# Masks in quarters of the array, a scale and a bias moved into weights, the Newton step on VectorE, and a new order of the work

## What was changed

- The mask matmuls of a score step: four of 64 rows by 64 columns of the array in place of two of 128 by 128, each writing 64 rows of one bank from 64 rows of the mask table.
- The norm's gain is multiplied into w1 in the setup, and the norm's bias goes through w1 into the first bias (`gather_biases`, `move_biases`, once). The turned norm is then copied once to float16 by ScalarE, and VectorE takes the low half from the PSUM bank, where it read a second, float32 copy before. The bank is released by VectorE.
- The second bias is the 86th row of the last chunk of w2, with a row of the hidden tile held at 64; GpSimd's addition of it is gone.
- The Newton step is three operations on VectorE (`norms`) in place of four on GpSimd.
- All planned times are new, with a list of sequence starts for each of four stages in place of one list, and so the order on every engine and the use of the banks are new.

```diff
     later = np.tile(np.concatenate([before, own], 1), (2, 1))
     first = later.copy()
-    first[:WIN, :WIN] = MASKED
+    first[:, :WIN] = MASKED
     put("mask_first", np.tile(first, (1, 4)))
...
-STARTS = [-1084, 13059, 27198, 41340, 55477, 69615, 83756, 97894, 112036, 126177, 140319, 154457, 168599, 182734, 196875, 211009]
+STARTS = {
+    "linear": [-10877, 93245, 193849, 294643, 395489, 496304, 597070, 697903, 798642, 899461, 1000205, 1101000, 1201877, 1302654, 1403567, 1504184],
+    0: [-7628, 92970, 193861, 294732, 395483, 496057, 597050, 697884, 798497, 899369, 1000177, 1100890, 1201889, 1302681, 1403404, 1504014],
+    1: [-7880, 92984, 193831, 294616, 395412, 496200, 596971, 697775, 798692, 899345, 1000258, 1101069, 1201836, 1302526, 1403172, 1503311],
+    "out": [-7556, 95787, 195639, 294289, 393491, 495804, 597541, 697313, 801391, 897651, 1003508, 1104805, 1204391, 1318933, 1401893, 1540071],
+}
...
+        "ss": [[138161, 145656, 153349, 163630], [291226, 299828, 305836, 317616]],
+        "norms": [[142121, 149610, 158617, 170367], [296900, 302830, 314298, 318430]],
+        "rope": [[140005, 147600, 156721, 163873], [293371, 302710, 308797, 318170]],
...
-        "norms": [[18318, 19562, 20652, 21694], [38807, 39374, 40127, 43031]],
...
-        "b2": [[30481], [52376]],
...
+def stage_of(kind, l):
+    return "linear" if kind in LINEAR else "out" if kind in OUT else l
...
-                for n, start in enumerate(STARTS):
+                for n, start in enumerate(STARTS[stage_of(kind, l)]):
...
-            "o": [(act_o, 1)], "wo": [(dve_wo, 1)], "sh": [(dve_sh, 1)], "h2t": [(act_h2t, 2)],
+            "o": [(act_o, 1)], "wo": [(dve_wo, 1)], "sh": [(dve_sh, 1)], "h2t": [(dve_h2t, 1)],
...
-                    sp.dma_start(b2_rows[:, l, :], b2[l:l + 1, :].to_broadcast([P, D])).then_inc(done, 16)
+                    sp.dma_start(w2_sb[HID - 256:HID - 255, l, 2, :], b2[l:l + 1, :]).then_inc(done, 16)
...
+                def gather_biases(to):
+
+                    pe.wait_ge(loaded[1], 16 * LOADS[1])
+                    for l in range(DEPTH):
+                        for half in range(2):
+                            for c, (at, n) in enumerate(HID_CHUNKS):
+                                col, w_at = 3 * D + 2 * (6 * l + 3 * half + c), half * HID + at
+                                pe.matmul(to[0:n, col:col + 2], whole_w1[l][:, w_at:w_at + n], ln_cols[:, l, :],
+                                          start=True, stop=True)
+
                 def aqkv(st, banks):
 
                     to = take(banks, 0)
                     pe.wait_ge(*act_yt.at(st))
+                    if st.name() == BIASES_WITH:
+                        gather_biases(to)
                     pe.matmul(to[:, 0:3 * D], y_cols[:, st.j * P:(st.j + 1) * P], w_la[:, :],
                               start=True, stop=True).then_inc(pe_aqkv.of(st), 1)
...
-                    for half in range(2):
-                        pe.matmul(to[half][:, :], ident_h[:, :], mask_h[:, min(j, 1), :], start=True, stop=False,
-                                  skip_group_check=True)
+                    for w in range(2):
+                        for half in range(2):
+                            rows = slice(half * DH, (half + 1) * DH)
+                            pe.matmul(to[half][w * WIN:(w + 1) * WIN, :], ident_h[rows, rows],
+                                      mask_h[rows, min(2 * j + w, 1), :], start=True, stop=False, skip_group_check=True)
...
-                                           w2_sb[0:n, st.l, c, :], start=(c == 0), stop=(c == 2))
+                            rows = slice(0, n + 1 if c == 2 else n)
+                            mm = pe.matmul(to[:, j * D:(j + 1) * D], hidden[rows, c, j * P:(j + 1) * P],
+                                           w2_sb[rows, st.l, c, :], start=(c == 0), stop=(c == 2))
                     mm.then_inc(pe_w2.of(st), 1)
 
...
-                    for to in (h2_cols[:, 0, :], h2_whole):
-                        act.activation(to, bank[b[0]][:, :], ACT.Identity, bias=ln_cols[:, st.l, 1:2],
-                                       scale=ln_cols[:, st.l, 0:1]).then_inc(act_h2t.of(st), 1)
+                    copy(h2_cols[:, 0, :], bank[b[0]][:, :]).then_inc(act_h2t.of(st), 1)
...
+                    gain = ln_cols[:, l, 0:1]
+                    act.activation(gain, gain, ACT.Copy, scale=W_SCALE).then_inc(gains, 1)
                     for whole, halves in ((whole_wqkv[l], wqkv_sb[:, l, :, :]), (whole_w1[l], w1_sb[:, l, :, :])):
-                        act.activation(halves[:, 0, :], whole, ACT.Copy, scale=W_SCALE).then_inc(halved, 1)
+                        if whole is whole_wqkv[l]:
+                            act.activation(halves[:, 0, :], whole, ACT.Copy, scale=W_SCALE).then_inc(halved, 1)
+                        else:
+                            act.wait_ge(gains, l + 1)
+                            act.activation(halves[:, 0, :], whole, ACT.Identity,
+                                           scale=gain).then_inc(halved, 1)
 
...
+                def norms(st, b):
+
+                    l, a = st.l, st.j % 2
+                    y, t, r = qk_guess[l][:, a, :], qk_step[l][:, a, :], qk_rnorm[l][:, a, :]
+                    dve.wait_ge(*act_guess.at(st))
+                    dve.tensor_tensor(t, y, y, ALU.mult).then_inc(dve_rnorm.of(st), 1)
+                    dve.wait_ge(*dve_rnorm.at(st, 1))
+                    dve.scalar_tensor_tensor(out=t, in0=t, scalar=-0.5, in1=qk_ss[l][:, a, :], op0=ALU.mult,
+                                             op1=ALU.mult).then_inc(dve_rnorm.of(st), 1)
+                    dve.wait_ge(*dve_rnorm.at(st, 2))
+                    dve.wait_ge(*pool_qk.at(st, back=2))
+                    dve.scalar_tensor_tensor(out=r, in0=t, scalar=1.5, in1=y, op0=ALU.add,
+                                             op1=ALU.mult).then_inc(dve_rnorm.of(st), 1)
 
...
-                    dve.tensor_tensor(h2_cols[:, 1, :], h2_whole, h2_cols[:, 0, :],
+                    dve.tensor_tensor(h2_cols[:, 1, :], bank[b[0]][:, :], h2_cols[:, 0, :],
...
-                    dve.wait_ge(*pool_b2.at(st))
...
-                        of = b1_cols[0:n, l, 0, c:c + 1]
-                        dve.tensor_scalar(of, of, W_SCALE, None, ALU.mult).then_inc(ready[l], 1)
-                    for n, (whole, halves) in enumerate(((whole_wqkv[l], wqkv_sb[:, l, :, :]),
-                                                         (whole_w1[l], w1_sb[:, l, :, :]))):
+                    gain = ln_cols[:, l, 0:1]
+                    dve.wait_ge(gains, l + 1)
+                    for n, (whole, halves, by) in enumerate(((whole_wqkv[l], wqkv_sb[:, l, :, :], W_SCALE),
+                                                             (whole_w1[l], w1_sb[:, l, :, :], gain))):
                         dve.wait_ge(halved, 2 * l + n + 1)
-                        dve.scalar_tensor_tensor(out=halves[:, 1, :], in0=whole, scalar=W_SCALE, in1=halves[:, 0, :],
+                        dve.scalar_tensor_tensor(out=halves[:, 1, :], in0=whole, scalar=by, in1=halves[:, 0, :],
                                                  op0=ALU.mult, op1=ALU.subtract).then_inc(ready[l], 1)
+                    if l == 0:
+                        dve.wait_ge(ready[l], 2)
+                        dve.memset(hidden[DH:P, 2, :], W_SCALE).then_inc(ready[l], 1)
+
+                def move_biases(of):
+
+                    for l in range(DEPTH):
+                        for half in range(2):
+                            for c, (_, n) in enumerate(HID_CHUNKS):
+                                at = 3 * D + 2 * (6 * l + 3 * half + c) + 1
+                                to = b1_cols[0:n, l, half, c:c + 1]
+                                dve.tensor_scalar(to, of[0:n, at:at + 1], to, 1.0 if half else W_SCALE, ALU.add,
+                                                  ALU.mult).then_inc(biases_ready, 1)
 
                 def turn_tables(l):
                     for w, (names, by) in enumerate(((("q_cos", "q_sin"), QK_SCALE), (("k_cos", "k_sin"), 1.0))):
...
-                def norms(st):
-
-                    l, a = st.l, st.j % 2
-                    y, t = qk_guess[l][:, a, :], qk_step[l][:, a, :]
-                    pool.wait_ge(*act_guess.at(st))
-                    pool.tensor_tensor(t, y, y, ALU.mult).then_inc(pool_rnorm.of(st), 1)
-                    pool.wait_ge(*pool_rnorm.at(st, 1))
-                    pool.tensor_tensor(t, t, qk_ss[l][:, a, :], ALU.mult).then_inc(pool_rnorm.of(st), 1)
-                    pool.wait_ge(*pool_rnorm.at(st, 2))
-                    pool.tensor_scalar(t, t, -0.5, 1.5, ALU.mult, ALU.add).then_inc(pool_rnorm.of(st), 1)
-                    pool.wait_ge(*pool_rnorm.at(st, 3))
-                    pool.wait_ge(*pool_qk.at(st, back=2))
-                    pool.tensor_tensor(qk_rnorm[l][:, a, :], y, t, ALU.mult).then_inc(pool_rnorm.of(st), 1)
...
-                def bias(st):
-
```

(134 more changed lines are left out.)

27 lines of the change are left out of this document (8 added, 19 removed), and 32 rows, old and new, of tables (HOLD, TIMES).

## The program it belongs to

```python
x = x + layernorm(linear_attention(layernorm(x)))     # 16 heads of 8, causal, elu(x)+1, Wo
y = layernorm(x)
for l in range(2):
    h = shift_token(y)                                # second half of the channels one row later
    q, k, v = split(h @ wqkv[l])                      # 8 heads of 64
    q, k = l2norm(q) * q_scale[l], l2norm(k) * k_scale[l]
    q, k = rotary_xpos(q, k)
    sim = 8.0 * q @ k.T                               # windows of 64, each sees itself and the one before
    sim = where((i < j) | (i > j + 64) | (j == -1), -max, sim)
    y = y + (softmax(sim) @ v) @ wo[l]
    h = shift_token(y)
    h = (h - mean(h)) / sqrt(var(h) + 1e-5) * ln_g[l] + ln_b[l]
    a, g = split(h @ w1[l] + b1[l])                   # 341 each
    y = y + (a * gelu(g)) @ w2[l] + b2[l]
out = x + layernorm(y)
```

## Baseline

| what | value |
|---|---|
| time, median of 3 runs | 1745.91 us (1745.42 to 1746.58) |
| the profiled execution: its time, its span | 1746.58 us, 1746.6 us |
| TensorE (PE) busy | 1575.0 us, 90% |
| VectorE (DVE) busy | 1375.7 us, 79% |
| ScalarE (ACT) busy | 1383.1 us, 79% |
| GpSimd (POOL) busy | 1292.7 us, 74% |
| chain of waits that ended last, by engine | PE 38%, ACT 27%, POOL 14%, issue 10%, DVE 10% |
| mean granted TensorE clock | 0.977 |

### Its profile

The page is one execution under the profiler, slowest core; times in us unless marked ns, Lnnn a source line. Parts: engine busy times, 40 slices in busy tenths (PEclk is TensorE's granted clock), DMA queues, the critical chain, the costliest instruction groups (busy, mean ns, idle before and its releaser), DMA issues.

```text
span 1746.6 us, 50872 instructions
## 1 busy us (share of the span) xinstructions
PE 1575.0 (90%) x17892; PEld 1110.9 (64%) x18020; DVE 1375.7 (79%) x3503; ACT 1383.1 (79%) x4309; POOL 1292.7 (74%) x1717
## 2 busy tenths in 40 slices
PE   4687999999999999999999999999999999998874
PEld 2364666767666676766766676676667666666643
DVE  4667778788888878888888888888897888877462
ACT  3366688897989888798888879798888879888773
POOL 2465778788777878878787887778788777778562
PEclk8798999999999999999999999999999999999997
DMA  4010111011011101101110101111110111111101
GB/s 129 7 29 7 35 23 35 11 29 40 21 35 35 35 17 31 39 22 33 35 35 17 44 26 26 29 35 35 31 37 19 26 29 35 29 35 29 29 23 31
DMA packets 58135, 54.51 MB, mean 31 GB/s; under 512 B 7538, under 2 KB 42780, under 8 KB 57756
## 3 DMA queue, kind: packets, MB, share of 16 engines
q1 hardware_dynamic: 57884, 51.25, 11.6%
HBM read 13.48 MB, written 8.39 MB: 13 GB/s over the span
## 4 chain that ended last, share of the span: by engine, by line
PE 38%; ACT 27%; POOL 14%; issue 10%; DVE 10%; DMA 0%; POOLq 0%; SPq 0%; ACTq 0%; DVEq 0%
ACT probs L928 8%; PE bank L690 5%; POOL qk_rows L1341 5%; POOL qk_rows L1338 5%; PE bank L717 4%; PE bank L641 4%; DVE room L1106 3%; PE bank L785 3%; PE bank L745 3%; PE bank L702 3%; PE bank L657 3%; PE bank L756 3%; PE bank L729 3%; ACT probs_t L819 3%; ACT h_cols L819 2%
## 5 line engine op out<-in xcount | busy, mean ns | idle before, releaser
L928 ACT ACTIVATE probs<-bank,s_low 128x128 f32<-128x128 f32 x1024 | 361.2, 395 | 20.3 <-DVE s_low L1154 19.7
L1338 POOL TENSOR_TENSOR qk_rows<-qk_rows,qk_tmp 128x512 f32<-128x512 f32 x256 | 332.8, 1300 | 8.6 <-DVE qk_tmp L1142 8.5
L1351 POOL TENSOR_TENSOR probs<-probs,s_rden 128x512 f32<-128x512 f32 x256 | 265.1, 1057 | 61.8 <-DVE s_rden L1163 61.8
L690 PE MATMUL bank<-wqkv_sb,h_cols 128*128 128x512 f16 x1152 | 277.6, 386 | 20.7 <-DVE h_cols L1117 14.9
L1341 POOL TENSOR_TENSOR qk_rows<-qk_rows,qk_rnorm 128x512 f32<-128x512 f32 x256 | 271.3, 1060 | 20.1
L928 ACT ACTIVATION_READ_ACCUMULATOR probs<-bank,s_low 128x1 f32 x1024 | 240.8, 235 | 0.0
L690 PEld LDWEIGHTS bank<-wqkv_sb,h_cols 128*128 128x128 f16 x1152 | 105.7, 99 | 167.6 <-issue 38.3
L819 ACT ACTIVATE probs_t<-bank 128x512 f32<-128x512 f32 x256 | 143.8, 620 | 63.9 <-PE bank L729 62.7
L1139 DVE TENSOR_TENSOR qk_rows<-bank,rope 128x512 f32<-128x512 f32 x256 | 174.9, 683 | 13.2 <-POOL qk_rows L1341 13.1
L1125 DVE TENSOR_REDUCE qk_sum<-qk_sq 128x16 f32<-128x1024 f32 x128 | 154.1, 1204 | 34.0 <-ACT qk_sq L887 33.7
L1106 DVE TENSOR_TENSOR room<-bank,const 128x512 f32<-128x512 f32 x256 | 158.6, 680 | 26.2 <-PE bank L641 26.2
(11 more groups left out here) (154 smaller groups left out, 3654.9 us busy)
## 6 DMA issues: line engine op xcount, KB each, us to landing
v_even<-v_rows SPq DMA_DIRECT2D x224, 128.0 KB, 2.3
x_in<-in_L_attn_x SPq DMA_DIRECT2D x16, 256.0 KB, 3.1
kept_rows<-x_in SPq DMA_DIRECT2D x16, 256.0 KB, 2.7
x_back<-kept_rows SPq DMA_DIRECT2D x16, 256.0 KB, 2.9
out<-x_back SPq DMA_DIRECT2D x16, 256.0 KB, 2.8
qk_rows<-in_constants SPq DMA_DIRECT2D x1, 1024.0 KB
hidden<-in_L_ffn_wqkv SPq DMA_DIRECT2D x1, 768.0 KB
qk_rows<-in_L_ffn_wqkv SPq DMA_DIRECT2D x1, 768.0 KB
```

The source lines that it names most:

```text
L690: mm = pe.matmul(to[:, :], h_cols[st.l][:, x_half, st.j * P:(st.j + 1) * P], wqkv_sb[:, st.l, w_half, w * INNER:(w + 1) * INNER], start=(n ...
L928: act.activation(probs[st.l][:, n, :], bank[b[half]][:, c * P:(c + 1) * P], ACT.Exp, bias=s_low[st.l][:, a, n:n + 1], accum_out=s_sum[st.l ...
L1338: pool.tensor_tensor(rows(w), rows(w), qk_tmp[l][:, w, :], ALU.add).then_inc(pool_qk.of(st), 1)
L1351: pool.tensor_tensor(probs[l][:, mine, :], probs[l][:, mine, :], s_rden[l][:, a, mine].unsqueeze(2).to_broadcast([P, PAIRS, P]), ALU.mult) ...
```

## Expected

TensorE, 95% busy in the steady stretch, was taken to bound the kernel. From 1746 us, 27 for quarter masks and 14 for a sooner Newton result with the new order came off: 1705 us, range 1680 to 1738.

## Measured

Faster: a run takes 2.1% less time than it did.

| kernel | median, us | runs | ratio to before, 95% interval |
|---|---|---|---|
| before | 1746.24 | 1745.42 to 1747.93 | |
| the change | 1707.91 | 1707.36 to 1709.11 | 0.9786 (0.9772 to 0.9800) |

The change makes the kernel 38.3 us faster. The forecast was 1705 us.

What follows compares the result with a forecast made beforehand.

Steps and rivals of the forecast that it cites:

- Time and direction: Whole kernel: 1705 us, range 1680 to 1738; chances faster 0.86, within 0.2% 0.04, slower 0.10.
- Quarters of the array run together: TensorE's mask matmuls: four quarter masks cost one pass, as four 64x64 score matmuls run together; 128 steps save some 27 us.
- What TensorE saves is what the kernel saves: TensorE, 95% busy in the steady stretch, bounds the kernel; other engines matter only through 19 us of idle per 400.
- The second bias is off the path: GpSimd's bias addition, 41.1 us, goes off the path; the bias rides on a row of the last chunk for nothing.
- The Newton step and the new order give 14 us: The Newton result comes sooner; with the new order, up to a quarter of the steady stretch's idle goes, some 14 us.
- VectorE's price: VectorE gains three small operations of at most 0.19 us, up to 70 us, off the path; 79% busy before, 83% after.
- The strongest way to the other side: New order and longer VectorE queue make TensorE wait, doubling its idle, 80 us: about 1795 us; milder, 1755; slower 0.10.
- Filling stays: Start of the kernel: TensorE's 27 us of idle in the first 50 us stays.
- The 103 us a sequence: TensorE, busy 381.1 of 400 us in the steady stretch: sixteen sequences cost about 103 us each.

## Review

### Why the prediction was right in its sum and wrong in its terms

The main cause of the measured 38.3 us is two savings that need no new order: masks in quarters of the array and gain and biases folded into weights. With these two alone, in the order of before and with the Newton step on GpSimd, the kernel took 1717.1 us against 1746.3 us, 29.2 of the 38.3 us. The masks alone gave 13.6 us, the folding alone 16.0 us. The new order and the Newton step on VectorE add 9.2 us, and only as a pair: the new order with the Newton step left on GpSimd took 1735.9 us, the old order with it on VectorE 1800.4 us, where the old order with it on GpSimd took 1717.1 us. What the pair improved is TensorE's waiting for VectorE, 46.0 us before and 24.3 us after.

Point by point:

- *Time and direction.* 1705 us forecast, 1707.9 us measured, inside 1680 to 1738. That was in good part luck. The terms of the sum were 27 us for the masks and 14 us for a Newton result that comes sooner with the new order; the folding was held to be off the path and had no term. Measured in the kernel of before, the masks gave 13.6 us and the folding 16.0 us, and on top of both the new order with the moved Newton step gave 9.2 us. If the 14 us are read as all that isn't masks, 25.2 us stand against them. One term was too large by about as much as the rest was too small.
- *Quarters of the array run together.* Right, and read from the right row. The four quarter matmuls of 512 columns take 0.24 us where two full-array ones took 0.43 us (0.19 us more), near the 0.21 us a step of the forecast. The scores behind them, which are 64 by 64 themselves, get through 0.06 us sooner as well, and where the step ahead of the masks stands on a part of the array the masks save 0.30 us and not 0.19. So TensorE saves some 37 us in the order of before and 39 us in the new one, more than the 27 of the sum. The Trainium skill has a rule that bears on this: its page TensorEngine Tiling (Array Packing), section Key Properties, says that changing the tiling mode drains TensorE. By that rule full-array masks between a step on a part of the array and the scores need two changes, quarter masks one, while behind a full-array step both need one; the trace agrees, with 0.30 against 0.19 us. No run took the change of mode by itself, and the 0.06 us behind the first score stay unexplained.
- *What TensorE saves is what the kernel saves.* This step failed. "TensorE is busy 95%" was taken to mean that its savings reach the end. With the quarter masks alone the kernel fell only 13.6 of 37 us, and TensorE's waits for GpSimd rose from 40.6 to 53.2 us. With the folding in place too, the same masks were worth 14.1 us; with the folding, the new order and the Newton step on VectorE already there, 24.2 us. So a term of the sum depends on how near the next engines stand and in what order they work, and here GpSimd was near although it was busy only 74%.
- *The second bias is off the path.* This failed too. GpSimd's 32 additions of 1.29 us were held to be idle-time work and were left out of the sum. Taking them away, with the quarter masks in place, brought the kernel from 1733.8 to 1722.7 us: 11 of the 41 us that they took. GpSimd issues in order, so the normalized rows and probabilities behind such an addition, for which TensorE waits, come later by it. This path is shown only in part: TensorE's waits for GpSimd fell by 3.3 us (53.2 to 49.9), and the rest is spread over other waits.
- *The Newton step and the new order give 14 us.* Mis-sized, and not by the way that was forecast: the pair gave 9.2 us. A Newton result that comes sooner would show as less waiting of TensorE for the normalized rows. That wait is 22.0 us before, 21.0 us with masks and folding in the order of before, and 20.9 us in the changed kernel. What fell is TensorE's waiting for VectorE, from 45.4 us with masks and folding alone to 24.3 us. The new order does need the moved step: with the Newton step back on GpSimd the wait for the normalized rows is 47.9 us.
- *VectorE's price.* Up to 70 us forecast, 86.4 us measured in the three groups; the first of the three takes 314 ns for 16 elements a partition, not 190. It reads two operands in SBUF, and 95 of its 128 instructions began while a GpSimd instruction of over 0.4 us was under way: their median is 270 ns, that of the other 33 is 164 ns. VectorE's total rose by only 31 us, since other groups became shorter: the last operation of the feature map by 19.9 us (below), the last norm's scaling by 15.5 us, the low half of the turned norm by 6.5 us. Its share is 82%, forecast 83%.
- *The strongest way to the other side.* It was that a longer VectorE queue makes TensorE wait, at about 1795 us (1746 + 80 - 27 is 1799). It is real, and whether it shows depends on the order: with the change's contents in the old order the kernel took 1800.4 us, and 1804.9 us with the Newton step at another place of VectorE's queue, with VectorE at 34% and 37% of the chain of waits. VectorE's added 82 us of busy time (1361.8 to 1443.3 us in those two kernels) went into the time nearly one for one, 83.3 us, though VectorE was idle a fifth of the span. That the two numbers are so near isn't shown to be more than coincidence: between these two kernels TensorE's waits rose by 26 us for GpSimd and 15 us for VectorE, and its granted clock was at the lower level for some 24 us more of the middle of the run. The new order takes the same step in without that loss.
- *Filling stays.* Right: 26 us of TensorE's first 50 us are idle after, 27 before. (The 103 us a sequence were off without a bearing on the sum: 4458 of 17892 matmul records in 400 us make 100 us.)

What stays open: why the new order bears the Newton step on VectorE and the old one doesn't, item by item. All planned times differ, and no run changed one engine's order alone. Each order was tried with the Newton step at one place of GpSimd's queue, the old order at two places of VectorE's.

### What to carry to other kernels

On engines that issue in a fixed order, "off the path" can't be read from a busy share: 41 us of additions on an engine at 74% cost 11 us, and 82 us of work added to one at 79% came with a loss of 83 us in one order and with a gain in another. A saving on the busiest engine is worth only what the other engines let through: 14 of 37 us in the order of before, 24 of 39 in the new one. A saving on the next engine needn't raise that: masks and folding simply added. Judge a move of work between engines together with its order: each half of this one lost, by 19 and by 83 us, and the pair won 9.

### What the runs showed of the hardware

A VectorE operation with both tensors in SBUF takes longer when it meets a long GpSimd instruction. The clearest group is the one that finishes the linear attention's feature map, before:

```profile
L1078 DVE SCALAR_TENSOR_TENSOR la_phi<-la_tb,la_phi 128x256 f32<-128x256 f32 x64 | 48.6, 778 | 1.3 <-ACT la_tb L864 1.3
```

And the same group in the changed kernel:

```profile
L1117 DVE SCALAR_TENSOR_TENSOR la_phi<-la_tb,la_phi 128x256 f32<-128x256 f32 x64 | 28.7, 449 | 7.9 <-ACT la_tb L894 7.9
```

The same work takes 778 ns on average before and 449 ns after. Sorting the 64 instructions by whether a GpSimd instruction of over 0.4 us was under way when they began (with over 0.06 us left), the median before is 1020 ns for the 44 that met one and 369 ns for the 20 that didn't; after it is 537 ns for 18 and 418 ns for 46. Fewer of them meet in the new order. In the old order with masks and folding the mean was 903 ns with the Newton step on GpSimd and 769 ns with it on VectorE, 46 of 64 meeting one in both; in the new order with the step on GpSimd it was 628 ns, with 34. A VectorE reduction with a single SBUF input (the sums of squares, 16 results a partition) takes 186 ns in the median before, for the 105 that met one and for the 23 that didn't. Operations that read a PSUM bank don't differ either (the linear mask, 512 elements, 680 ns before and 682 ns after, and the low half of the turned norm went from 885 to 682 ns when its input moved from SBUF to a bank). On the page SBUF — State Buffer, section Who interferes with whom, the Trainium skill says that a VectorE instruction with two SBUF inputs contends with a GpSimd instruction that reads SBUF. This trace agrees, by the 1020 against 369 ns.

Two bfloat16 mask matmuls issued back to back left one record in the trace of the kernel before, with both weight loads recorded, in all 128 steps (256 weight loads, 128 matmuls). Comparing a group's busy time across such kernels misleads (49.2 us before, 52.8 us after, for a step that became 0.19 us shorter); the starts of the neighbours don't.
